# Keys packed and reversed by the norm itself, v's silu and the first quad's v conv moved into the turns

## The chip, the cores and the metric

The kernel runs on all eight cores of one Trainium2 chip, each on its own half sequence, with no traffic between cores. The metric is the device time of the slowest core in microseconds (us). One quad is four heads.

## What is computed

Three layers on four sequences of 256 tokens, 256 wide, in fp32: half an FFN with eight experts and a shared part, a linear-attention layer with 16 heads of 128, and the same FFN again. The change lies in the attention layer:

```python
q, k, v = (silu(short_conv(x @ W, conv)) for W, conv in ((Wq, conv_q), (Wk, conv_k), (Wv, conv_v)))   # 4 taps
q, k = l2norm(q), l2norm(k)                       # per head
beta = sigmoid(x @ Wb)
gexp = exp(-exp(A_log) * softplus(x @ Wf1 @ Wf2 + dt_bias))
# per token:
S = S * gexp_t
upd = (v_t - k_t . S) * beta_t
S = S + outer(k_t, upd)
o_t = (q_t . S) * Dk ** -0.5
# then
on = o * rsqrt(mean(o * o) + eps) * o_norm_w * silu(x @ Wg + bg)
out = on @ Wo
```

## The kernel before

Tokens are two chunks of 128. After `ffn(0)` comes `prepare()`, then four turns `turn(q)`, one for each quad, a tail for the last quad, and `ffn(1)`. A turn does the recurrence of quad q by seven levels of doubling (l = 0 to 6), with the heads in two pairs g. One level is a ring: DVE masks the products of `decayed` (PE, L1489) and transposes (`mask` L1122 to L1128, `turn_inverses` L1161); PE forms `product` (L1504); ACT copies it (`pcopy`, L619); PE forms `growth` (L1517); DVE subtracts it (`grow`, L1152; at l = 5 L1149 first). POOL multiplies the decays in (`level`, L494 and L497) and scales the keys (`scale_keys`, L518), ACT packs them for PE (`pack`, L726).

Into the same turn, quad q+1 is prepared: projections on PE (`item`: k, q and v L1600, g L1605, gate L1611), their copies and the first tap on ACT (`evacuate` L664 and L666), the other three taps on DVE (`conv`, L1203: six instructions for a name such as k0, three for each of its two heads), silu on ACT (`silu`, L738; v's in two halves, the second reversed, L735 and L736), the norms' sums on PE (sk, sq: L1626), the decays (`softplus`, `decays` L773), `norm` (L1224) and `set_up` (L1086, L1087). For q of 1 and more the output of quad q-1 is finished there too (`tail`): PE's L1581 multiplies by Wo and needs DVE's L1184 (`tail` step 5).

Order on each engine is that of the code. Three tables set it: `SCHEDULE` (for each level: the items that PE runs ahead of the growth, between its pairs, and behind), `LAST` for the last turn, and `PREPARE`. DVE's convs follow `CONVS`. Nothing is reordered by a scheduler; each wait is on a semaphore written by hand.

The names in the rows of the change section and below: nearly all buffers are parts of one tile, so they read "arena"; pb0 to pb7 are the PSUM banks. `kqs[0]`, `kqs[1]` hold k and q of the quad in preparation, `kr` its keys per chunk, the second chunk reversed, `krp` the packed keys, `kq` the keys and queries times their decays, `vs` v. `keys(q)` (ACT) copies `kqs[0]` into `kr` (L709) and into `krp` (L717). The item dg0 (PE, L1632) multiplies keys by queries for `set_diagonal` (DVE, L1095).

The weights `hw` of the k, q and v projections have one buffer. SP loads the next quad's into it (1536 KB) once PE has done the last item of the quad that used them:

```python
sp.wait_ge(S["pj_full"], ITEM_AT[q, "v1"] + 1)
head_projections(q + 2)
```

The first such load (q = -1) waits for `prepare`'s item v1, and turn 0's item k0 waits for the load (`head_in`).

## Time and profile before

| | us |
|---|---|
| median of 3 runs | 438.96 (438.86 to 442.84) |
| the profiled execution | 437.11 |
| its span on the slowest core (core 1) | 435.2 |
| spans of the eight cores | 425.5 to 435.2 |
| busy on core 1: PE, DVE, ACT, POOL | 376.7, 268.4, 190.3, 149.9 |

The busy times are averages over stages with different limits. By the first L1489 and L1095 of each turn, `prepare` runs from 108 to 142.8 us, turn 0 to 201.3, turn 1 to 259.9, turn 2 to 318.7, turn 3 and the tail to 373, and `ffn(1)` to the end. PE's busy time is modelled at its ends, so a stage has to be read from the waits in it.

### The profile page before, as it was taken

How to read it: one execution, taken by the hardware profiler on the slowest of the kernel's cores; microseconds unless marked ns; L12 is line 12 of the kernel's file. 1: busy time of each engine (PE TensorE's matmuls, PEld its weight loads, DVE VectorE, ACT ScalarE, POOL GpSimd, SP SyncE). 2: the span in 40 equal slices, each digit the busy share in tenths (PEclk: the TensorE clock that was granted, in tenths of full speed). 3: DMA queues.
4: the chain of work that ended last, by engine and by line, in shares of the span. 5: the costliest groups of instructions: out<-in, count | busy, mean ns of one | idle time of the engine just before them, and what ended most of it. 6: DMA issues, size and time to landing. Idle time of an engine off the chain costs nothing.

```text
span 435.2 us, 6510 instructions; the slowest of 8 cores (425.5 to 435.2 us)
## 1 busy us (share of the span) xinstructions
PE 376.7 (87%) x2210; PEld 317.5 (73%) x2210; DVE 268.4 (62%) x692; ACT 190.3 (44%) x397; POOL 149.9 (34%) x270
## 2 busy tenths in 40 slices
PE   5799999998881986699978799797888999899995
PEld 5677777776751975478867498786678887889983
DVE  4443444433589699947799687989676543433432
ACT  2111111111488776736638857467743656121100
POOL 8100000000003875644837439747369620000000
PEclk9969999999997799959989999989999999999999
DMA  6999960000013102101004020000078070000000
GB/s 164 300 314 333 305 192 0 2 0 0 3 35 134 26 0 83 64 1 50 24 2 147 1 69 30 0 2 1 2 217 290 3 158 0 2 0 2 2 0 12
DMA packets 13295, 32.28 MB, mean 74 GB/s; under 512 B 3408, under 2 KB 6864, under 8 KB 11728
## 3 DMA queue, kind: packets, MB, share of 16 engines
q1 hardware_dynamic: 13264, 31.88, 24.0%
q8 instruction: 18, 0.29, 0.3%
q14 instruction: 13, 0.11, 0.1%
HBM read 31.75 MB, written 0.13 MB: 73 GB/s over the span
## 4 chain that ended last, share of the span: by engine, by line
PE 56%; DVE 27%; ACT 8%; issue 3%; DMA 3%; POOL 1%; SPq 1%; POOLq 0%; ACTq 0%; DVEq 0%
DVE arena L1203 14%; PE pb L1407 7%; PE pb L1489 5%; PE pb L1600 4%; PE pb L1409 4%; PE pb L1373 3%; DVE arena L1161 3%; PE pb L1517 3%; DMA arena<-expert_w 3%; PE pb L1429 3%; PE pb L1394 3%; PE pb L1430 2%; PE pb L1303 2%; PE pb L1418 2%; PE pb L1417 2%
## 5 line engine op out<-in xcount | busy, mean ns | idle before, releaser
L1203 DVE SCALAR_TENSOR_TENSOR arena<-arena 128x256 f32<-128x256 f32 (+1 forms) x144 | 72.5, 573 | 13.3 <-ACT arena L666 13.3
L518 POOL TENSOR_TENSOR arena<-arena 128x256 f32<-128x256 f32 x56 | 41.7, 765 | 78.9 <-ACT arena L726 52.1
L1489 PE MATMUL pb<-arena 128*128 128x192 f32 x224 | 49.3, 347 | 1.1 <-POOL arena L497 1.1
L468 POOL TENSOR_TENSOR arena<-masks,arena 128x256 f32<-128x256 f32 x8 | 5.0, 644 | 117.7 <-DVE arena L1072 117.7
L494 POOL TENSOR_TENSOR arena<-arena 128x256 f32<-128x256 f32 x56 | 41.9, 747 | 7.6 <-PE pb L1489 7.4
L1504 PE MATMUL pb<-arena 128*128 128x128 f32 x192 | 30.7, 293 | 14.9 <-DVE arena L1161 14.7
L1600 PE MATMUL pb<-xnT,arena 128*128 128x256 f32 (+1 forms) x192 | 41.4, 364 | 1.2 <-ACT arena L666 0.5
L1504 PEld LDWEIGHTS pb<-arena 128*128 128x128 f32 x192 | 26.4, 200 | 21.6 <-issue 12.8
L1489 PEld LDWEIGHTS pb<-arena 128*128 128x128 f32 x224 | 37.9, 200 | 2.6 <-POOL arena L497 2.0
L1517 PE MATMUL pb<-arena 128*128 128x128 f32 x192 | 34.0, 294 | 6.5 <-ACT arena L619 6.4
L1407 PE MATMUL pb<-arena 128*128 128x256 f32 (+1 forms) x192 | 39.5, 328 | 0.0
L1517 PEld LDWEIGHTS pb<-arena 128*128 128x128 f32 x192 | 28.2, 195 | 12.8 <-ACT arena L619 11.6
L1600 PEld LDWEIGHTS pb<-xnT,arena 128*128 128x128 f32 x192 | 33.2, 200 | 5.4 <-ACT arena L666 0.7
L1407 PEld LDWEIGHTS pb<-arena 128*128 128x128 f32 x192 | 31.0, 191 | 3.1 <-issue 0.3
L497 POOL TENSOR_TENSOR arena<-arena 128x128 f32<-128x128 f32 x56 | 30.2, 540 | 0.0
L1152 DVE TENSOR_TENSOR arena<-arena,pb 128x256 f32<-128x256 f32 x48 | 19.4, 404 | 14.8 <-PE pb L1517 14.5
L597 ACT ACTIVATE arena<-pb 128x256 f32<-128x256 f32 x12 | 4.6, 384 | 52.8 <-PE pb L1409 52.8
L1161 DVE STREAM_TRANSPOSE arena<-arena 128x512 f32<-128x512 f32 x40 | 27.4, 693 | 0.0
L1303 PE MATMUL pb<-ones,ident_wide 128*128 128x128 f32 x186 | 24.5, 289 | 2.7 <-POOL ident_wide L433 2.7
L726 ACT COPY arena<-arena 128x256 f32<-128x256 f32 x48 | 19.5, 414 | 15.3 <-POOL arena L518 15.3
L664 ACT COPY arena<-pb 128x512 f32<-128x512 f32 (+1 forms) x24 | 12.5, 520 | 30.8 <-PE pb L1600 30.7
L1303 PEld LDWEIGHTS pb<-ones,ident_wide 128*128 128x128 f32 x186 | 23.4, 203 | 3.1 <-POOL ident_wide L433 2.7
(206 smaller groups left out, 758.1 us busy)
## 6 DMA issues: line engine op xcount, KB each, us to landing
arena<-expert_w SPq DMA_DIRECT2D x12, 1088.0 KB, 17.0
arena<-head_w SPq DMA_DIRECT2D x4, 1536.0 KB, 8.3
arena<-expert_scale SPq DMA_DIRECT2D x12, 320.0 KB, 13.0
arena<-gate_w SPq DMA_DIRECT2D x4, 514.0 KB, 3.7
arena<-out_w SPq DMA_DIRECT2D x4, 512.5 KB, 4.7
...
```

Source lines behind the costliest of these rows:

```text
L494: nc.gpsimd.tensor_tensor(k2[:, :, 0:2 * nb], k2[:, :, 0:2 * nb], first.unsqueeze(3).broadcast_to([P, 2, 2 * nb, m]), ALU.mult).then_inc(S ...
L497: nc.gpsimd.tensor_tensor(k2[:, :, 2 * nb:3 * nb], k2[:, :, 2 * nb:3 * nb], first[:, :, nb:2 * nb].unsqueeze(3).broadcast_to([P, 2, nb, m] ...
L518: nc.gpsimd.tensor_tensor(r2, r2, by.unsqueeze(3).broadcast_to([P, QH, nb, m]), ALU.mult).then_inc(S["kr_scaled"], 1)
L726: nc.scalar.copy(view(krp[l % 2][:, 2 * g, :], 0, (m, CHUNKS), (2 * m, P // m), (1, m)), earlier).then_inc(S["packed"], 1)
L1161: V.transpose(flat2(vw[q % 2][:, 1, units, :]), flat2(vw[q % 2][:, 0, units, :])).then_inc(VW_UPD[g], 1)
L1203: V.scalar_tensor_tensor(out=acc[z][:, h, :], in0=raw[z][:, h, i:i + width], scalar=small[:, hp, h, 4 * z + i:4 * z + i + 1], in1=acc[z][: ...
L1303: MM(pb[bank][:, 0:P], ident, ones[:, :], start=True, stop=True)
L1407: MM(o, weights(f, every, C_GU + kt * 384 + t * P, P), xe[g % 2][:, kt, col], start=kt == 0, stop=False)
L1489: last = MM(bank[:, hh].rearrange("p z (n m) -> p z n m", m=m), krp[l % 2][:, h, :], later, start=True, stop=True)
L1504: last = MM(pb[PR][:, :].rearrange("p (c h n m) -> p h c n m", c=CHUNKS, h=QH, m=m)[:, h], bt[:, h, :], earlier, start=True, stop=True)
L1517: last = MM(pb[DG[g]][:, 0:W].rearrange("p (c e n m) -> p e c n m", c=CHUNKS, e=2, m=m)[:, hh], pt[:, h, :], later, start=True, stop=True)
L1600: last = MM(bank[:, (h - 2 * hh) * width:(h - 2 * hh + 1) * width], hw[:, h, c:c + P], xnT[:, kt, T - width:T], start=kt == 0, stop=kt == ...
```

## The change

`norm` of the keys no longer writes `kqs[0]` in place: two `tensor_tensor` instructions, one for a chunk, write `kr`, the second reversed. `keys` is gone, and level 0's packed keys come from `pack`. `set_up` works from `kr`, for all four heads at once, in three instructions instead of four. v's silu of quad q moves from the turn before into turn q, level 3. The v items and convs of the next quad move from levels 2 and 3 to levels 4 and 5, and q0's conv from level 1 to 2. In `prepare`, the first quad's v items on PE move behind the first `decayed`, its v convs on DVE into levels 0 and 1 of turn 0, its v silu into level 3 of turn 0; turn 0's other convs go one level later. The waits on `kr_set` and `kr_made` become one wait on `kr_set`.

```diff
-SCHEDULE = [(["kt0", "g0"], ["g1"], ["k0"]), (["k1"], [], ["q0"]), (["q1"], [], ["v0"]), (["v1"], [], ["vt0"]),
-            (["vt1"], [], ["sk0", "sk1"]), (["sq0"], [], ["gt0"]), (["gt1"], [], ["dg0"])]
+SCHEDULE = [(["kt0", "g0"], ["g1"], ["k0"]), (["k1"], [], ["q0"]), (["q1"], [], []), ([], [], ["vt0", "v0"]),
+            (["vt1", "v1"], [], ["sk0", "sk1"]), (["sq0"], [], ["gt0"]), (["gt1"], [], ["dg0"])]
...
-PREPARE = ["k0", "k1", "q0", "q1", "g0", "g1", "v0", "v1", "sk0", "sk1", "sq0", "dg0"]
+PREPARE = ["k0", "k1", "q0", "q1", "g0", "g1", "sk0", "sk1", "sq0", "dg0", "v0", "v1"]
...
@@ ACT, pack @@
+                if l == 0:
+                    act.wait_ge(S["qk_made"], 2 * q + 1)
+                else:
+                    act.wait_ge(S["kr_scaled"], CHUNKS * (LEVELS * q + l))
...
@@ ACT, prepare @@
                 evacuate(-1, "g0")
                 silu(0, 0, kqs[0])
-                for name in ("g1", "v0"):
-                    evacuate(-1, name)
+                evacuate(-1, "g1")
                 silu(0, 1, kqs[1])
                 act.preload_act_table_set("natural_log_exp_and_others")
-                for name in ("v1", "sk0"):
+                softplus(-1, 0)
+                for name in ("sk0", "sk1", "sq0"):
                     evacuate(-1, name)
-                softplus(-1, 0)
-                evacuate(-1, "sk1")
                 for step in (1, 2):
                     softplus(-1, step)
-                evacuate(-1, "sq0")
+                for g in range(2):
+                    pack(0, 0, g)
                 decays(-1)
-                keys(0)
-
-                act.preload_act_table_set("silu_and_others")
-                silu(0, 2, vs)
-                act.preload_act_table_set("natural_log_exp_and_others")
...
@@ ACT, turn @@
+                    if l == 0 and q == 0:
+                        for name in ("v0", "v1"):
+                            evacuate(-1, name)
...
                     if l == 3:
                         act.preload_act_table_set("silu_and_others")
+                        silu(q, 2, vs)
                         if prep:
-                            for z in range(2):
-                                silu(hp, z, kqs[z])
+                            silu(hp, 0, kqs[0])
                     if l == 4:
                         if prep:
-                            silu(hp, 2, vs)
+                            silu(hp, 1, kqs[1])
...
                     if l == 6 and prep:
-                        keys(q + 1)
+                        for g in range(2):
+                            pack(q + 1, 0, g)
...
@@ DVE @@
+                for c in range(CHUNKS):
+                    kk = kr[q % 2][:, QH * c:QH * (c + 1), :]
+                    V.tensor_tensor(kq[q % 2][:, :, c, :], backward(kk) if c else kk, gk[:, c], ALU.mult)
+                V.tensor_tensor(kq[q % 2][:, :, 2, :], qq, gk[:, OUT], ALU.mult).then_inc(S["kr_set"], 1)
...
-            CONVS = {0: ["k0"], 1: ["k1", "q0"], 2: ["q1", "v0"], 3: ["v1"]}
+            CONVS = {0: ["k0"], 1: ["k1"], 2: ["q0", "q1"], 4: ["v0"], 5: ["v1"]}
+            FIRST_CONVS = {1: ["k0"], 2: ["k1", "q0"], 3: ["q1"], 4: ["v0"], 5: ["v1"]}
...
+                if z == 0:
+                    if hp >= 2:
+                        dve.wait_ge(S["pj_free"], ITEM_FREED[hp - 1, "kt0"])
+                    kk, rn = [v.rearrange("p (h c t) -> p c h t", h=QH, c=CHUNKS) for v in (kqs[0], flat2(acc[0]))]
+                    for c in range(CHUNKS):
+                        out_ = kr[hp % 2][:, QH * c:QH * (c + 1), :]
+                        last = V.tensor_tensor(backward(out_) if c else out_, kk[:, c], rn[:, c], ALU.mult)
+                    last.then_inc(S["qk_made"], 1)
+                    return
...
@@ DVE, prepare and turn @@
-                conv(-1, "v0")
                 next_beta()
-                conv(-1, "v1")
...
                     if prep and l == 6:
-                        set_up(q + 1, 0)
+                        set_up(q + 1)
                     if q >= 1 and l >= 1:
                         tail(q - 1, l - 1)
-                    if prep and l == 6:
-                        set_up(q + 1, 1)
...
+                    if q == 0 and l < 2:
+                        conv(-1, ("v0", "v1")[l])
@@ PE, prepare @@
                 for g in range(2):
                     decayed(0, 0, g)
+                for name in ("v0", "v1"):
+                    item(-1, name)
```

On PE, from the dg0 of `prepare` (L1632) into level 0 of turn 0. L1489 is `decayed`, L1605 the g items, L1600 the k, q and v items, L1504 `product`. Before:

```order
L1632 MATMUL pb<-arena 128x128 x4
L1489 MATMUL pb<-arena 128x3x64 x4
L1605 MATMUL pb<-arena 128x256 x2
L1489 MATMUL pb<-arena 128x3x64 x2
L1605 MATMUL pb<-arena 128x256 x2
L1489 MATMUL pb<-arena 128x3x64 x2
L1600 MATMUL pb<-xnT,arena 128x256 x4
L1504 MATMUL pb<-arena 128x2x64 x4
```

And now (line numbers of the changed file: L1625 is dg0, L1483 `decayed`, L1594 and L1599 the items, L1498 `product`):

```order
L1625 MATMUL pb<-arena 128x128 x4
L1483 MATMUL pb<-arena 128x3x64 x4
L1594 MATMUL pb<-xnT,arena 128x256 x8
L1599 MATMUL pb<-arena 128x256 x2
L1483 MATMUL pb<-arena 128x3x64 x2
L1599 MATMUL pb<-arena 128x256 x2
L1483 MATMUL pb<-arena 128x3x64 x2
L1594 MATMUL pb<-xnT,arena 128x256 x4
L1498 MATMUL pb<-arena 128x2x64 x4
```

The eight L1594 behind the first `decayed` are v0 and v1 of the first quad, which stood ahead of `prepare`'s sums before; the last four L1594 are turn 0's k0.

On DVE, the end of turn 1: from the norm of q in level 5 (L1224, now L1221) over `set_up` (L1086 and L1087, now L1073 and L1074) and the tail's step 5 (L1184, now L1170) to the diagonal of turn 2 (L1095, now L1081). Before:

```order
L1224 SCALAR_TENSOR_TENSOR arena<-arena 128x512
L1086 TENSOR_TENSOR arena<-arena 128x2x256
L1087 TENSOR_TENSOR arena<-arena 128x2x128
L1184 TENSOR_TENSOR arena<-arena 128x512
L1086 TENSOR_TENSOR arena<-arena 128x2x256
L1087 TENSOR_TENSOR arena<-arena 128x2x128
L1152 TENSOR_TENSOR arena<-arena,pb 128x2x2x64 x2
L1190 TENSOR_TENSOR x_res<-x_res,pb 128x256
L1095 TENSOR_TENSOR arena<-pb,anti_wide 128x512
```

And now:

```order
L1221 SCALAR_TENSOR_TENSOR arena<-arena 128x512
L1189 SCALAR_TENSOR_TENSOR arena<-arena 128x256 x6
L1073 TENSOR_TENSOR arena<-arena 128x4x128 x2
L1074 TENSOR_TENSOR arena<-arena 128x4x128
L1170 TENSOR_TENSOR arena<-arena 128x512
L1138 TENSOR_TENSOR arena<-arena,pb 128x2x2x64 x2
L1176 TENSOR_TENSOR x_res<-x_res,pb 128x256
L1081 TENSOR_TENSOR arena<-pb,anti_wide 128x512
```

The six L1189 are v1's conv; the tail's step 5, which stood behind the first half of `set_up`, now stands behind that conv and the whole of `set_up`.

## Rows read from the trace of the kernel before

**Rows 1.** The page, chain that ended last, lines by share.

```profile
DVE arena L1203 14%; PE pb L1407 7%; PE pb L1489 5%; PE pb L1600 4%; PE pb L1409 4%; PE pb L1373 3%; DVE arena L1161 3%; PE pb L1517 3%; DMA arena<-expert_w 3%; PE pb L1429 3%; PE pb L1394 3%; PE pb L1430 2%; PE pb L1303 2%; PE pb L1418 2%; PE pb L1417 2%
```

**Rows 2.** Timeline of DVE, `prepare`: start, us, engine, line [idle before, releaser].

```profile
130.65 4.82 DVE L1203 SCALAR_TENSOR_TENSOR arena<-arena 128x256 f32<-128x256 f32 x6
...
136.60 1.21 DVE L1218 SCALAR_TENSOR_TENSOR arena<-arena 128x1024 f32<-128x1024 f32 x1
```

**Rows 3.** Timeline of ACT, `prepare`.

```profile
125.96 0.84 ACT L666 ACTIVATE arena<-pb,arena 128x256 f32<-128x256 f32 x2
...
134.22 1.06 ACT L762 ACTIVATE arena<-arena 128x1024 f32<-128x1024 f32 x1
...
135.89 0.63 ACT L702 ACTIVATE arena<-arena 128x512 f32<-128x512 f32 x1
```

**Rows 4.** Timeline of PE, `prepare` and level 0 of turn 0.

```profile
123.45 3.72 PE L1600 MATMUL pb<-xnT,arena 128*128 128x256 f32 x16 [0.16 <-ACT arena L684]
...
140.73 2.05 PE L1632 MATMUL pb<-arena 128*128 128x128 f32 x8 [8.72 <-ACT arena L709]
142.57 2.77 PE L1489 MATMUL pb<-arena 128*128 128x192 f32 x8
...
148.61 1.89 PE L1600 MATMUL pb<-xnT,arena 128*128 128x256 f32 x8
```

**Rows 5.** DMA issues in 122 to 136 us and in 228 to 242 us, with us to landing.

```profile
arena<-head_w SPq DMA_DIRECT2D x1, 1536.0 KB, 8.3
...
arena<-head_w SPq DMA_DIRECT2D x1, 1536.0 KB, 7.2
```

**Rows 6.** Windows of 4 us: busy us of PE, PEld, DVE, ACT, POOL; granted clock; DMA.

```profile
136.00:140.00 4.00, 0.00 (x0) 0.00 (x0) 3.56 (x7) 2.67 (x7) 0.00 (x0) 0.50 0.00 0
...
188.00:192.00 4.00, 4.00 (x22) 3.36 (x19) 2.02 (x7) 2.30 (x6) 1.11 (x2) 0.50 0.01 2
...
224.00:228.00 4.00, 4.00 (x16) 3.32 (x15) 3.79 (x13) 0.29 (x1) 0.00 (x0) 0.57 0.00 0
```

**Rows 7.** Timeline of DVE, turn 0: `grow` of levels 1 and 5, the next diagonal.

```profile
155.24 0.41 DVE L1152 TENSOR_TENSOR arena<-arena,pb 128x256 f32<-128x256 f32 x1
...
189.27 0.45 DVE L1149 TENSOR_TENSOR arena<-arena,pb 64x64 f32<-64x64 f32 x2 [4.97 <-PE pb L1523]
...
201.36 0.69 DVE L1095 TENSOR_TENSOR arena<-pb,anti_wide 128x512 f32<-128x512 f32 x1 [1.60 <-PE pb L1632]
```

**Rows 8.** Timeline of DVE, turn 1, levels 1, 3, 5 and 6.

```profile
216.89 5.70 DVE L1203 SCALAR_TENSOR_TENSOR arena<-arena 128x256 f32<-128x256 f32 x12
...
232.80 0.41 DVE L1152 TENSOR_TENSOR arena<-arena,pb 128x256 f32<-128x256 f32 x1
...
235.87 5.08 DVE L1203 SCALAR_TENSOR_TENSOR arena<-arena 128x256 f32<-128x256 f32 x6
...
250.07 0.45 DVE L1149 TENSOR_TENSOR arena<-arena,pb 64x64 f32<-64x64 f32 x2 [3.73 <-PE pb L1523]
...
256.32 0.69 DVE L1086 TENSOR_TENSOR arena<-arena 128x512 f32<-128x512 f32 x1
```

**Rows 9.** L1203 by form, 216.8 to 222.6 us (level 1 of turn 1): busy, mean ns.

```profile
L1203 DVE SCALAR_TENSOR_TENSOR arena<-arena 128x128 f32<-128x128 f32 x6 | 3.4, 624 | 0.0
L1203 DVE SCALAR_TENSOR_TENSOR arena<-arena 128x256 f32<-128x256 f32 x6 | 2.4, 471 | 0.0
```

**Rows 10.** Timeline of ACT, turn 1, levels 3 to 5.

```profile
231.81 1.28 ACT L819 ACT_TABLE_LOAD   x1
233.11 1.58 ACT L738 ACTIVATE arena<-arena 128x1024 f32<-128x1024 f32 x2
...
240.98 0.63 ACT L735 ACTIVATE arena<-arena 128x512 f32<-128x512 f32 x1 [2.80 <-DVE arena L1203]
...
248.01 0.58 ACT L619 COPY arena<-pb 128x512 f32<-128x512 f32 x1
```

**Rows 11.** Timeline of PE, level 6 of turn 1.

```profile
256.70 1.89 PE L1581 MATMUL pb<-arena 128*128 128x256 f32 x8
```

More of the change, by code:

```diff
@@ L49 @@
 OUT_ACCS = (0, 1 + 2 * F)
-SCHEDULE = [(["kt0", "g0"], ["g1"], ["k0"]), (["k1"], [], ["q0"]), (["q1"], [], ["v0"]), (["v1"], [], ["vt0"]),
-            (["vt1"], [], ["sk0", "sk1"]), (["sq0"], [], ["gt0"]), (["gt1"], [], ["dg0"])]
-LAST = [(["kt0"], [], []), (["gt0"], [], []), (["gt1"], [], []), (["vt0"], [], []), (["vt1"], [], []),
+SCHEDULE = [(["kt0", "g0"], ["g1"], ["k0"]), (["k1"], [], ["q0"]), (["q1"], [], []), ([], [], ["vt0", "v0"]),
+            (["vt1", "v1"], [], ["sk0", "sk1"]), (["sq0"], [], ["gt0"]), (["gt1"], [], ["dg0"])]
+LAST = [(["kt0"], [], []), (["gt0"], [], []), (["gt1"], [], []), ([], [], ["vt0"]), (["vt1"], [], []),
         ([], [], []), ([], [], [])]
-PREPARE = ["k0", "k1", "q0", "q1", "g0", "g1", "v0", "v1", "sk0", "sk1", "sq0", "dg0"]
+PREPARE = ["k0", "k1", "q0", "q1", "g0", "g1", "sk0", "sk1", "sq0", "dg0", "v0", "v1"]
 def schedule(turn):
@@ L483, in level @@
                 if l == 0:
-                    pool.wait_ge(S["kr_set"], 2 * q + g + 1)
+                    pool.wait_ge(S["kr_set"], q + 1)
                 else:
@@ L505, in scale_keys @@
                 if l == 0:
-                    pool.wait_ge(S["kr_made"], CHUNKS * (q + 1))
+                    pool.wait_ge(S["kr_set"], q + 1)
                     pool.wait_ge(S["pj_full"], ITEM_AT[q - 1, "dg0"] + 1)
@@ L702, in evacuate @@
                         nc.scalar.activation(rn, rn, ACT.Exp, scale=-0.5).then_inc(S["rn_made"], 1)
-            def keys(q):
-                act.wait_ge(S["qk_made"], 2 * q + 1)
-                kk = kqs[0].rearrange("p (h c t) -> p c h t", h=QH, c=CHUNKS)
-                for c in range(CHUNKS):
-                    nc.scalar.copy(kr[q % 2][:, QH * c:QH * (c + 1), :], backward(kk[:, c]) if c else kk[:, c]
-                                   ).then_inc(S["kr_made"], 1)
-                if q:
-                    act.wait_ge(S["al_full"], lv(q - 1, LEVELS - 2, 1) + 1)
-                for c in range(CHUNKS):
-                    even = view(kk[:, c], (P - 2) * c, (T, QH), (2 - 4 * c, 64))
-                    nc.scalar.copy(krp[0].rearrange("p h (n s) -> p h n s", s=2)[:, :, :, c], even).then_inc(S["packed"], 1)
             def pack(q, l, g):
                 m = 1 << l
-                act.wait_ge(S["kr_scaled"], CHUNKS * (LEVELS * q + l))
+                if l == 0:
+                    act.wait_ge(S["qk_made"], 2 * q + 1)
+                else:
+                    act.wait_ge(S["kr_scaled"], CHUNKS * (LEVELS * q + l))
                 if lv(q, l, g) >= 4:
@@ L1073, in next_beta, with set_up @@
                                 ALU.mult).then_inc(S["beta2_made"], 1)
[L1075 to L1077 removed]
+            def set_up(q):
                 dve.wait_ge(S["qk_made"], 2 * q + 2)
[L1079 removed]
+                dve.wait_ge(S["ge_made"], QH * (q + 1))
                 if q >= 2:
                     dve.wait_ge(S["o1_full"], q - 1)
[L1083 to L1084 removed]
+                gk = ge.rearrange("p (h c t) -> p c h t", h=QH, c=CHUNKS)
                 qq = kqs[1].rearrange("p (h t) -> p h t", h=QH)
[L1086 to L1088 removed]
+                for c in range(CHUNKS):
+                    kk = kr[q % 2][:, QH * c:QH * (c + 1), :]
+                    V.tensor_tensor(kq[q % 2][:, :, c, :], backward(kk) if c else kk, gk[:, c], ALU.mult)
+                V.tensor_tensor(kq[q % 2][:, :, 2, :], qq, gk[:, OUT], ALU.mult).then_inc(S["kr_set"], 1)
             def set_diagonal(q):
@@ L1223, in norm @@
                 dve.wait_ge(S["rn_made"], 2 * hp + z + 1)
-                V.scalar_tensor_tensor(out=kqs[z], in0=kqs[z], scalar=float(P) ** -0.5 if z else 1.0,
+                if z == 0:
[7 more added lines that the diff above has]
+                    return
+                V.scalar_tensor_tensor(out=kqs[z], in0=kqs[z], scalar=float(P) ** -0.5,
                                        in1=flat2(acc[z]), op0=ALU.mult, op1=ALU.mult).then_inc(S["qk_made"], 1)
@@ L1249, in prepare @@
                 norm(0, 1)
-                for g in range(2):
-                    set_up(0, g)
+                set_up(0)
                 first_level(0)
@@ L1271, in turn @@
                             norm(q + 1, g)
+                    if q == 0 and l < 2:
+                        conv(-1, ("v0", "v1")[l])
                     if prep:
-                        for name in CONVS.get(l, []):
+                        for name in (CONVS if q else FIRST_CONVS).get(l, []):
                             conv(q, name)
@@ L1473, in decayed @@
                 if l == 0:
-                    pe.wait_ge(S["kr_set"], 2 * q + g + 1)
+                    pe.wait_ge(S["kr_set"], q + 1)
                 else:
@@ L1661, in prepare @@
                 token_weights()
-                for name in ("g0", "g1", "v0", "v1"):
+                for name in ("g0", "g1"):
                     item(-1, name)
```

13 lines of the change are left out of this document (2 added, 11 removed).

## The prediction

> **What bounds the kernel now.** I read the chain that ended last first: the largest line in it is DVE's conv, L1203, with 14% of the span [rows 1], so DVE is on the path between the FFNs. Then the waits of DVE in each turn, because a turn is not bound by one engine. Up to level 4 DVE is full of convs and PE waits for it; at level 5 DVE itself stands, 4.97 us in turn 0 and 3.73 us in turn 1 [rows 7, 8]. The change moves the two v convs from the full levels to the empty ones. What is to be asked is which ring ends last once they are gone, and what hangs behind their new place. Last I read the granted clock: it fell to half where PE had stood in `prepare`, in levels 5 and 6 of turn 0, and before turn 1's level 3 [rows 6].
>
> The sums are made against the profiled execution, 437.11 us (span 435.2 and 1.9 around it); the median of the three runs is 438.96, so 1.9 above, and a difference is carried over as it is.
>
> **Prepare.** ACT loses v's two evacuations ahead of the softplus, each 1.3 us (a copy of 0.5 and L666's 0.84), and sq0's two steps now come ahead of it, 1.2 us (from L762's end at 135.3 to L702's at 136.5) [rows 3]. So the softplus ends at 135.3 - 2.6 + 1.3 = 134.0. DVE no longer has v1's conv there (4.82 us, beside POOL) and can start L1218 at 134.0 in place of 136.60 [rows 2]: 2.6 us earlier. dg0, 2.05 us on PE [rows 4], stood between `set_up` and `decayed` because it waited for ACT's copies; now it needs only the norms and is over first. Since `set_up` now waits for all four decays, I book 1.2 of it. `decayed` starts at 142.6 - 3.8 = 138.8. norm and `set_up` have the same work as before: two instructions of half the length for one, reversed access included, and three for four; I take 0.1 us more for the norm (bounds -0.1 and 0.3).
>
> **The wait that the change adds.** That gain does not get out of level 0. Behind `decayed` (2.77 us, to 141.5) PE now runs v0 and v1, 16 passes: 3.5 us by the row at full clock, 7 at half [rows 4]. PE stood before, as in the row of 136 to 140 us [rows 6], and I take the clock to come back part of the way through: v1 ends at 146 (bounds 145 and 148.5). Only then does SP issue the load of the next quad's projection weights, which turn 0's k0 waits for. (Behind SP's wait stand only the loads for turn 1 and the gate's, which wait for later items anyway.) Before, v1 was over at 127.2 and the load had landed long before 148.61, where k0 ran [rows 4]. A load takes 7.2 to 8.3 us from its issue [rows 5]. k0 starts at 146 + 8 = 154 (152.2 to 156.8). `product` of level 1 is behind k0 on PE, `pcopy` behind k0's evacuation and the softplus on ACT. From k0's start to level 1's `grow` at 155.24 [rows 7] it took 6.6 us, of which 0.9 was k0's conv on DVE, now behind; so `grow` comes at 154 + 5.7 = 159.7, 4.5 us late. PE stands about 5 us for the load, so k0 and `product` probably run at half clock: up to 1.7 more, I take 1.2.
>
> **Rest of turn 0.** From level 1's `grow` to level 2's is DVE's part of the ring, 3.1 us (from 232.80 to 235.87 [rows 8]), and the convs. They were k1 and q0, 2.4 and 3.4 [rows 9]; now v1 and k0, 4.8 alone and, with the 1.8 that POOL's work cost q0, 6.6. Level 2's `grow` was at 155.24 + 3.1 + 5.6 = 163.9 and comes at 159.7 + 3.1 + 6.6 = 169.4. From there DVE has less to do (no v1 of 4.6 to 5.1) and ACT's list decides. Level 3, from `pcopy` to `pcopy`: copy and pack 0.9, table load 1.3, v's silu 1.1, k's 1.0 (L738 was two silus in 1.58), vt0's copy 0.5, v0's evacuation 1.3, a square 1.0, pack 0.3, waits for PE's v0 0.9: 8.3. Level 4: copy and pack 0.9, vt1's copy and v1's evacuation 1.8, a wait for PE 0.4, then the stretch that took 7.0 us in turn 1 (240.98 to 248.01 [rows 10]) less v's silu 1.1 and the tail's and the gate's 1.6, plus q's silu 0.5: 8.2 with rounding. Level 5's `grow` comes 2.1 after its `pcopy` (248.01 and 250.07 [rows 8, 10]). With 4.1 from level 2's `grow` to level 3's `pcopy`: 169.4 + 4.1 + 8.3 + 8.2 + 2.1 = 192.1, against 189.27. Behind it: masks and norms 4.8, v1's conv 2.4 (POOL is quiet there), `set_up` 2.0, so `decayed` of turn 1 at 201.3. Before, the same stretch took 12.1 us, at half clock and with ACT's copies; it ends at 201.3 too. With the half clock at k0, turn 0 is 1.2 us late.
>
> **Turns 1 and 2.** Here no load is late. Level 1 of turn 1: only k1 (2.4 for 5.7), so level 2's `grow` comes at 220.0 (conv start 216.9 [rows 8], then 2.4 and the tail's copy 0.6). DVE's part of the ring 3.1 and 1.0 over PE give `pcopy` of level 3 at 224.1; its list 9.1 (8.3 with the tail's copy and a longer wait), level 4's list 9.3 (with the tail and the gate's silu): `pcopy` of level 5 at 242.5 and `grow` at 244.6, 5.5 us ahead of 250.07 [rows 8]. q0 and q1, at most 3.4 each beside POOL, fit below ACT's list. Then the bill: PE's L1581 waits for DVE's L1184, which now stands behind v1's conv and the second half of `set_up` (L1086 of 0.69 and L1087, 1.0 together [rows 8]). From `grow` to L1581 it took 256.70 - 250.07 = 6.6 [rows 8, 11]; now 6.6 + 2.4 + 1.0 - 0.3 = 9.7 or, with the norm, 9.8. L1581 starts at 254.4 in place of 256.7, and growth, dg0 and `decayed` follow it as before: 2.3 us gained. But PE is through its work ahead of L1581 at 256.7 - 5.5 = 251.2 and stands 3.2 us. Half clock over L1581 and what follows costs 1.5 (the row of 224 to 228 us [rows 6] is such a stretch). I take 1.5 us gained a turn, 3.0 in the two; bounds 0.3 loss and 2.4 gain each.
>
> If that conv met POOL's work it would cost what v1's costs now, 5.08 in place of 2.4 [rows 8], and the turn would gain nothing. By the Trainium skill, SBUF — State Buffer, "Who interferes with whom", a DVE instruction with two inputs in SBUF and a GpSimd instruction that reads SBUF hold each other off for a whole instruction; by this the trace's 624 ns for the 128-wide conv against 471 ns for the 256-wide one [rows 9] is such waiting, and the rule gives the conv 2.4 in level 5 and 5.1 beside POOL.
>
> **What costs nothing.** The last turn has no convs; vt0 waits for v's silu on ACT, which ends before PE gets there: 0 (up to 0.5). The second FFN's first four expert loads now wait for v's silu in turn 3, some 20 us later; that FFN takes the other four experts first, so the cover is 40 us and more. If it were gone, four loads of 1088 KB would be on the path.
>
> **Sum.** Turn 0 +1.2, turns 1 and 2 -3.0: -1.8 us. 437.11 - 1.8 = 435.3 for a profiled execution and **437.2 us** as a median. A measurement of this kernel can tell about 1% (4.4 us) from no change.
>
> **Rival A: the gains reach the end.** k0 starts at 152.2 and at full clock, turn 0 ends 2 to 3 us early, L1581 comes without half clock, and ACT's lists are shorter than I add up, 1 us in each turn: -2.5 - 2 x 3.4 = -9.3 at its best, some 431 at its middle (438.96 - 8). For it speaks that the convs do leave the full levels; against it the late load, which needs only the order in the text and a duration in the rows.
>
> **Rival B: slower.** One mechanism, PE's standing: for the load at turn 0 and for L1184 in turns 1 and 2. v1 runs wholly at half clock and ends at 148.5, k0 starts at 156.8 (+2.8), half clock costs the full 1.7 (+0.5), and levels 5 and 6 of turn 0 run at half clock as in the rows [rows 6] (+2.2 as against turn 1's 9.9 us). Turn 0 is then 6.7 us late, turns 1 and 2 lose 0.3 each: +7 at worst, 441.5 at the middle. It decides from 149 us on for the end of v1. For it: the half clock in the windows of 136 and 188 us [rows 6] came after just such waits. Against: with v's items in levels 3 and 4, PE is busier there than it was.
>
> **Rival C: not on the path.** If the load were issued earlier or its wait hidden behind DVE's masks, turn 0 alone would gain 4.5 us: 432.7. The order of PE's queue speaks against it.
>
> **Chances.** The forecast's own case, 434.7 to 440: 0.48. A and C together, below 434.6: 0.35. B, above 440: 0.17, of which more than 1% above 438.96 (443.3) 0.08. The range 431 to 442 leaves out about 2 in 10: the best of A and the worst of B. Faster by over 1%: 0.35; within 1%: 0.57; slower: 0.08.
>
> **What would show it.** In the profile after, L1594's k0 of turn 0 starts a good 7 us after v1's last L1594, released by a DMA; the first `decayed` stands near 139. Level 5's first L1135 of turn 1 comes 5 us earlier in its turn, DVE's six L1189 end there in 2.4 us, and PE waits for L1170 ahead of the Wo product. Turns 1 and 2 are 56 to 58.5 us where they were 58.6. The prediction is wrong if k0 does not wait, or if level 3 and 4 in turns 1 and 2 are not as long as ACT's list.

## The result and the profile after

The changed kernel takes 443.09 us, median of 20 runs, where the kernel before takes 438.21 on the same chips (20 runs): ratio 1.0108, 95% interval 1.0085 to 1.0132. It is 1.1% slower. Medians are of all executions of a kernel; ratios leave out those in which some cores ran at a lower clock than the rest. The prediction was 437.2 us and a range of 431 to 442, so it missed, and on the other side of no change.

The first thing to read is the list of cores, here its line of the slowest, after. The page and all rows below without a core are of core 4, the slowest.

```profile
span 439.3 us, 6504 instructions; the slowest of 8 cores (431.2 to 439.3 us)
...
core 4: 439.3 us, clock 0.949
```

The rows ahead of the prediction are of the slowest core before, core 1. Core 4's first FFN ends 2.9 us later than that core's did (111.0 us against 108.1), so 2.9 is taken off when times from the start are compared. To get rid of this and of the choice of a core, I measured stages on every core, from one landmark to the next: the end of the first FFN, the diagonal (L1081, L1095 before) that opens each turn, the end of attention. These are medians of the eight cores, with the range in brackets, worked out from the timelines of one profiled execution each:

```
us                  prepare  turn 0             turn 1             turn 2             turn 3
before              34.7     54.0 (53.2-58.6)   57.1 (57.1-60.2)   61.8 (58.7-61.9)   54.2
after               30.4     68.0 (65.0-70.1)   57.8 (56.1-58.0)   57.5 (55.4-58.1)   54.2
```

So `prepare` gained 4.3 us, turns 1 and 2 together 3.6 us (turn 1 lost 0.7, turn 2 gained 4.3), and turn 0 lost 14. It is also seen that the core whose rows I had, core 1, was the odd one in turn 0: 58.6 us, where the seven others took 53.2 to 55.8. Most of this lies behind level 5's `grow`: from there to the next diagonal core 1 took 12.1 us [rows 7] and the seven others 8.5, as core 2 does here (kernel before):

```profile
187.57 0.45 DVE L1149 TENSOR_TENSOR arena<-arena,pb 64x64 f32<-64x64 f32 x2 [3.37 <-PE pb L1523]
...
196.10 0.69 DVE L1095 TENSOR_TENSOR arena<-pb,anti_wide 128x512 f32<-128x512 f32 x1 [1.20 <-PE pb L1632]
```

In that stretch core 1 was at half clock; these are the windows around the one of [rows 6]:

```profile
184.00:188.00 4.00, 3.55 (x12) 2.30 (x12) 0.31 (x1) 2.96 (x6) 1.20 (x2) 0.50 0.00 0
...
192.00:196.00 4.00, 4.00 (x20) 3.71 (x20) 3.19 (x9) 0.00 (x0) 2.43 (x3) 0.50 0.00 0
```

Chain that ended last, after, answering to [rows 1]:

```profile
DVE arena L1189 9%; PE pb L1401 7%; PE pb L1483 5%; PE pb L1594 4%; PE pb L1403 4%; DMA arena<-expert_w 3%; PE pb L1511 3%; PE pb L1367 3%; PE pb L1423 3%; PE pb L1388 3%; PE pb L1424 2%; DVE arena L1147 2%; PE pb L1297 2%; PE pb L1412 2%; 
```

The conv (L1189, L1203 before) fell from 14% to 9% of the chain and the time still rose: what left it was replaced. Timeline of PE in `prepare` and level 0 of turn 0, answering to [rows 4]:

```profile
142.48 2.93 PE L1483 MATMUL pb<-arena 128*128 128x192 f32 x8 [0.99 <-DVE arena L1074]
145.21 3.85 PE L1594 MATMUL pb<-xnT,arena 128*128 128x256 f32 x16
...
156.32 3.44 PE L1594 MATMUL pb<-xnT,arena 128*128 128x256 f32 x8 [4.04 <-DMA arena<-head_w]
```

`decayed`, then v0 and v1, then k0 7.3 us after v1's end, released by the DMA and at half clock (3.44 us, 1.89 in [rows 4]). The windows of 4 us show the clock (the number after POOL's), answering to [rows 6]:

```profile
152.00:156.00 4.00, 0.28 (x2) 0.00 (x0) 3.42 (x9) 0.47 (x2) 2.10 (x4) 0.99 1.01 378
156.00:160.00 4.00, 3.68 (x12) 3.11 (x13) 0.00 (x0) 0.20 (x1) 0.00 (x0) 0.59 0.03 8
...
172.00:176.00 4.00, 0.64 (x4) 0.52 (x4) 4.00 (x12) 0.00 (x0) 2.13 (x5) 1.00 0.00 0
176.00:180.00 4.00, 2.49 (x10) 2.19 (x10) 4.00 (x11) 1.88 (x3) 0.84 (x2) 0.55 0.00 0
180.00:184.00 4.00, 4.00 (x18) 3.88 (x18) 3.85 (x14) 2.56 (x5) 2.18 (x5) 0.60 0.00 0
```

In the first of them PE stands and the DMA queues move 378 GB/s, the late load. At 172 us DVE is full and PE stands for it; it comes back at half clock and keeps it for over 4 us more:

```profile
175.36 0.68 PE L1498 MATMUL pb<-arena 128*128 128x128 f32 x4 [4.14 <-DVE arena L1147]
176.88 1.19 PE L1498 MATMUL pb<-arena 128*128 128x128 f32 x4 [0.83 <-DVE arena L1147]
```

The same four passes take 0.68 us and then 1.19. ACT, which had its own list to get through in this level, now waits twice for PE:

```profile
183.83 0.58 ACT L679 COPY arena<-pb 128x512 f32<-128x512 f32 x1 [1.43 <-PE pb L1611]
...
185.56 0.59 ACT L664 COPY arena<-pb 128x512 f32<-128x512 f32 x1 [1.14 <-PE pb L1594]
```

DVE in turn 0, answering to [rows 7]:

```profile
163.78 0.42 DVE L1138 TENSOR_TENSOR arena<-arena,pb 128x256 f32<-128x256 f32 x1 [8.05 <-PE pb L1511]
...
167.17 6.49 DVE L1189 SCALAR_TENSOR_TENSOR arena<-arena 128x256 f32<-128x256 f32 x12
...
197.74 0.45 DVE L1135 TENSOR_TENSOR arena<-arena,pb 64x64 f32<-64x64 f32 x2 [2.47 <-PE pb L1517]
```

DVE waits 8.05 us for level 1, then works through v1's and k0's convs. In turn 1, answering to [rows 8, 11], level 5's `grow` and what follows it:

```profile
250.51 0.45 DVE L1135 TENSOR_TENSOR arena<-arena,pb 64x64 f32<-64x64 f32 x2 [3.18 <-PE pb L1517]
...
255.38 2.46 DVE L1189 SCALAR_TENSOR_TENSOR arena<-arena 128x256 f32<-128x256 f32 x6
257.75 1.28 DVE L1073 TENSOR_TENSOR arena<-arena 128x512 f32<-128x512 f32 x2
...
259.56 0.68 DVE L1170 TENSOR_TENSOR arena<-arena 128x512 f32<-128x512 f32 x1
```

```profile
260.30 2.43 PE L1575 MATMUL pb<-arena 128*128 128x256 f32 x8 [2.99 <-DVE arena L1170]
```

The conv, the set-up and L1170 stand in a row, and PE waits 2.99 us for the last.

### The profile page after: what moved, and what is told of

Read it like the earlier page. It is cut to its first block, busy times and chain, and to the rows that moved or that the text cites. A ratio compares the mean times of both kernels' runs of the same rounds, so it can differ in the third digit from the quotient of the medians.

```text
span 439.3 us, 6504 instructions; the slowest of 8 cores (431.2 to 439.3 us)
## 1 busy us (share of the span) xinstructions
PE 378.3 (86%) x2210; PEld 319.6 (73%) x2210; DVE 258.8 (59%) x692; ACT 183.5 (42%) x387; POOL 142.0 (32%) x270
## 4 chain that ended last, share of the span: by engine, by line
PE 52%; DVE 24%; ACT 11%; DMA 5%; issue 5%; POOL 1%; SPq 1%; ACTq 0%; DVEq 0%; POOLq 0%
DVE arena L1189 9%; PE pb L1401 7%; PE pb L1483 5%; PE pb L1594 4%; PE pb L1403 4%; DMA arena<-expert_w 3%; PE pb L1511 3%; PE pb L1367 3%; PE pb L1423 3%; PE pb L1388 3%; PE pb L1424 2%; DVE arena L1147 2%; PE pb L1297 2%; PE pb L1412 2%; PE pb L1575 2%
## 5 line engine op out<-in xcount | busy, mean ns | idle before, releaser
L518 POOL TENSOR_TENSOR arena<-arena 128x256 f32<-128x256 f32 x56 | 39.7, 729 | 88.9 <-ACT arena L716 54.1
L1189 DVE SCALAR_TENSOR_TENSOR arena<-arena 128x256 f32<-128x256 f32 (+1 forms) x144 | 61.5, 496 | 8.9 <-ACT arena L666 8.9
L1483 PE MATMUL pb<-arena 128*128 128x192 f32 x224 | 50.2, 352 | 3.7 <-DVE arena L1074 2.5
L1594 PE MATMUL pb<-xnT,arena 128*128 128x256 f32 (+1 forms) x192 | 40.5, 358 | 5.3 <-DMA arena<-head_w 4.0
L1511 PE MATMUL pb<-arena 128*128 128x128 f32 x192 | 35.0, 301 | 9.4 <-ACT arena L619 9.3
L1483 PEld LDWEIGHTS pb<-arena 128*128 128x128 f32 x224 | 38.7, 203 | 5.5 <-DVE arena L1074 3.0
L494 POOL TENSOR_TENSOR arena<-arena 128x256 f32<-128x256 f32 x56 | 39.1, 698 | 9.6 <-PE pb L1483 9.5
L1594 PEld LDWEIGHTS pb<-xnT,arena 128*128 128x128 f32 x192 | 32.6, 197 | 9.9 <-issue 4.3
L1401 PE MATMUL pb<-arena 128*128 128x256 f32 (+1 forms) x192 | 39.5, 328 | 0.0
L1498 PE MATMUL pb<-arena 128*128 128x128 f32 x192 | 28.7, 283 | 8.8 <-DVE arena L1147 8.3
L1498 PEld LDWEIGHTS pb<-arena 128*128 128x128 f32 x192 | 25.5, 194 | 13.2 <-issue 9.2
L716 ACT COPY arena<-arena 128x256 f32<-128x256 f32 x56 | 22.5, 417 | 28.3 <-POOL arena L518 28.3
L497 POOL TENSOR_TENSOR arena<-arena 128x128 f32<-128x128 f32 x56 | 28.3, 505 | 0.0
L597 ACT ACTIVATE arena<-pb 128x256 f32<-128x256 f32 x12 | 4.6, 384 | 52.8 <-PE pb L1403 52.8
L1403 PE MATMUL pb<-arena 128*128 128x256 f32 (+1 forms) x96 | 23.5, 326 | 0.0
```

The lines of the kernel that those rows point to most:

```text
L494: nc.gpsimd.tensor_tensor(k2[:, :, 0:2 * nb], k2[:, :, 0:2 * nb], first.unsqueeze(3).broadcast_to([P, 2, 2 * nb, m]), ALU.mult).then_inc(S ...
L497: nc.gpsimd.tensor_tensor(k2[:, :, 2 * nb:3 * nb], k2[:, :, 2 * nb:3 * nb], first[:, :, nb:2 * nb].unsqueeze(3).broadcast_to([P, 2, nb, m] ...
L518: nc.gpsimd.tensor_tensor(r2, r2, by.unsqueeze(3).broadcast_to([P, QH, nb, m]), ALU.mult).then_inc(S["kr_scaled"], 1)
L1189: V.scalar_tensor_tensor(out=acc[z][:, h, :], in0=raw[z][:, h, i:i + width], scalar=small[:, hp, h, 4 * z + i:4 * z + i + 1], in1=acc[z][: ...
L1401: MM(o, weights(f, every, C_GU + kt * 384 + t * P, P), xe[g % 2][:, kt, col], start=kt == 0, stop=False)
L1403: last = MM(o, weights(f, every, C_QB + t * P, P), aw[g % 2][:, col], start=False, stop=True)
```

## The experiments

Two theories on turn 0 were open. L: the late load makes it long. D: DVE has the first quad's two v convs there on top of its own. All stages are medians of eight cores as above, from one profiled execution each, and ratios are to the kernel before on the same chip.

**load_ready.** The changed kernel, with the second quad's weights loaded early into room of their own:

```diff
+            sp.wait_ge(S["ffn_over"], 1)
+            sp.wait_ge(S["head_in"], 16)
+            for h in range(QH):
+                sp.dma_start(hw1[h], head_w[1][:, h, 0:C_F2]).then_inc(S["head_in"], 16)
```

> The changed kernel, with one thing else: the second quad's k, q and v projection weights have room of their own (in uu, krt, state, oT and sqo, all unused until turn 1) and are loaded when the first FFN is over, four loads of 393 KB, so turn 0's k0 no longer waits for v1. Theory L (the late load makes turn 0 long): PE's wait of 4.0 to 6.7 us for the load goes and k0 runs at full clock (1.9 in place of 3.5 us), so turn 0 is 60 to 63 us where the changed kernel has 65 to 70, and the whole is 5 to 7 us faster than the changed kernel, about 437. Theory D (turn 0 is long because DVE now also has the first quad's v convs in levels 0 and 1, each 4.8 to 6.5 us with its neighbour): PE's wait for the load turns into a wait for DVE at level 2, and turn 0 loses less than 2 us. Prepare stays 30.4, turns 1 and 2 stay 57.5.

433.84 us, ratio 0.9921 (0.9883 to 0.9959). Turn 0 fell from 68.0 to 60.1 us (58.7 to 62.9); k0 ran in 1.89 us on all eight cores. Theory L holds for 7.9 us of the 14, with turn 0 at the short end of its 60 to 63. By the two ratios the whole is some 8 us faster than the changed kernel, more than the 5 to 7 expected. Turns 1 and 2 were 57.3 and 57.9.

**v_items_back.** v's projections and evacuations in `prepare`, the convs still in turn 0:

```diff
-PREPARE = ["k0", "k1", "q0", "q1", "g0", "g1", "sk0", "sk1", "sq0", "dg0", "v0", "v1"]
+PREPARE = ["k0", "k1", "q0", "q1", "g0", "g1", "v0", "v1", "sk0", "sk1", "sq0", "dg0"]
...
-                    if l == 0 and q == 0:
-                        for name in ("v0", "v1"):
-                            evacuate(-1, name)
```

> The changed kernel with v's two projections of the first quad and their evacuations back in prepare, where they stood before; v's convs stay in turn 0's levels 0 and 1. ACT gets 2.6 us back ahead of the softplus, so prepare is 32 to 33.5 us (30.4 in the changed kernel); the load is early again. Theory L: turn 0 60 to 62, sum 4 to 5 us better than the changed kernel, about 438.5. Theory D: turn 0 66 or more, so the sum is 1 us better or worse than it.

433.65 us, ratio 0.9902 (0.9869 to 0.9935). `prepare` 33.4, turn 0 56.2 (55.2 to 58.9), below what either theory had said (60 to 62, or 66 and more). I had left out that the items stand in PE's own queue ahead of turn 0's level 0: they cost 3.9 us there beyond the load (60.1 to 56.2), and 2.8 in `prepare` (30.6 to 33.4).

**v_back.** The convs go back too:

```diff
                     square(0, z)
+                conv(-1, "v0")
                 next_beta()
+                conv(-1, "v1")
                 norm(0, 0)
...
-            FIRST_CONVS = {1: ["k0"], 2: ["k1", "q0"], 3: ["q1"], 4: ["v0"], 5: ["v1"]}
+            FIRST_CONVS = CONVS
```

> The changed kernel with all that concerns the first quad's v but its silu back in prepare: the two projections, their evacuations and both convs. Turn 0's convs are then those of turns 1 and 2. The rest of the change (packed keys, set-up by chunk, v's silu and later convs in the turns) stays. Prepare 33.5 to 34.5 us. Both theories give a short turn 0, 52 to 54 us (as the seven cores of the kernel before that took 53.2 to 55.8), with turns 1 and 2 at 57.5: 9 to 12 us less than the changed kernel, 431 to 434, which is 1 to 1.5% faster than the kernel before. If turn 0 stays above 58, something else of the change (v's silu in level 3, v0 and v1 of the next quad in levels 3 and 4) makes it long, which would be a third theory. With the two other runs it gives the shares: what load_ready gains is the load's, what this run gains above v_items_back is the two convs'.

427.61 us, ratio 0.9781 (0.9741 to 0.9820), 2.2% faster than the kernel before and better than the 431 to 434 expected. `prepare` 33.5, turn 0 51.0 (50.7 to 51.3), turns 1 and 2 56.7 and 57.6. In `prepare` the convs cost 0.1 us, in turn 0 5.2. So D holds beside L: the 17.0 us of turn 0 above this run are 7.9 for the load, 3.9 for the items and 5.2 for the convs, each measured with those named behind it still in place. The convs' part includes clock: in the changed kernel, load_ready and v_items_back all eight cores run at half clock around level 3 of turn 0, behind a wait of PE for DVE of 4.14 or 4.15 us, as in the row above; in v_back none does.

**warm_in_wait.** The changed kernel with dummy matmuls in the wait for the load:

```diff
+                    if q == 0 and l == 0:
+                        warm(30, PR)
                     for name in behind:
                         item(q, name)
```

> The changed kernel with 30 dummy matmuls of 128 columns (3.6 us at full clock by the 0.12 us that 128 columns take) on PE in turn 0 between the g items and k0, in the 4.0 to 6.7 us in which PE waits for the load. If half clock after that wait costs what I took (k0 3.5 us where it would be 1.9, product too), turn 0 is 1.5 to 2 us shorter on every core and the whole about 441.5. If the half clock there is not on the path or comes from something else, no change; where the matmuls run at half clock themselves they take 7 us and the wait is overrun by up to 3 us: slower.

441.55 us, ratio 1.0123 (1.0060 to 1.0185), no difference from the changed kernel's 1.0108 in the time of the whole. In the stages, turn 0 is 66.5 us (65.8 to 68.0) in place of 68.0 (65.0 to 70.1); the ranges overlap, and the profiled execution, at 437.60 us, was this kernel's fastest. PE on core 4:

```profile
146.83 6.86 PE L1297 MATMUL pb<-ones,ident_wide 128*128 128x128 f32 x60
154.29 1.97 PE L1594 MATMUL pb<-xnT,arena 128*128 128x256 f32 x8 [0.60 <-DMA arena<-head_w]
```

k0 runs at full clock (1.97 for 3.44). The half clock at k0 is worth some 1.5 us in k0's own row; that it shortens turn 0 by as much is likely, not shown. My filler was mis-sized: 30 matmuls are 60 passes here and took 6.86 us, not 3.6; on six of the eight cores they ended behind the load's landing, which takes from the gain.

**before_load_ready.** The same early load, in the kernel before, as a control of load_ready.

> Control: the kernel before with the second quad's projection weights in room of their own, loaded when the first FFN is over, the same edit as in load_ready. In the kernel before the load had landed long before k0 of turn 0, so if load_ready's gain (turn 0 from 68 to 60) came from the end of k0's wait and not from moving 1.5 MB of traffic away from level 0, this run is the kernel before: 437 to 439, ratio 0.997 to 1.003, turn 0 53 to 58. If moving the traffic itself helps, it is 2 us or more faster.

437.40 us, ratio 0.9982 (0.9952 to 1.0011), turn 0 54.2 us: nothing. So the edit by itself gains nothing where k0 has no wait, and what load_ready gained belongs to the late load. It doesn't part the wait from the traffic of 1.5 MB in level 0, since the kernel before has its load in `prepare`. This run shows another thing: turn 1 took 57.1 on four cores and 61.8 or 61.9 on the four others, with the same instructions. In windows of about 4 us the four short ones kept a granted clock of 1.00 all through, and the four long ones fell to about 0.6 in two places.

**keys_only.** The kernel before with the first half of the change alone: packed keys from the norm, set-up by chunk, no copies. Items, convs and silus as before.

```diff
-                V.scalar_tensor_tensor(out=kqs[z], in0=kqs[z], scalar=float(P) ** -0.5 if z else 1.0,
+                    for c in range(CHUNKS):
+                        out_ = kr[hp % 2][:, QH * c:QH * (c + 1), :]
+                        last = V.tensor_tensor(backward(out_) if c else out_, kk[:, c], rn[:, c], ALU.mult)
```

> The kernel before with the first half of the change alone: the norm writes the keys packed and backward, set-up by chunk for all heads, no copies by ScalarE. Order of the items, convs and silus as before. My step: the copies' end (dg0 and decayed need the norms only) is worth 1.2 us in prepare, and ahead of each later quad's first decayed 1 to 3 us in turns 0, 1 and 2 where PE stood for them; 4 to 7 us faster than the kernel before, 431 to 434. Rival: the keys were hidden and v_back's 10 us come from the other half, v's silu and convs in later levels: then this run is within 2 us of the kernel before, 436 to 438, and turns 1 and 2 keep 57 to 62 us.

438.91 us, ratio 0.9987 (0.9948 to 1.0026): the rival, and not my step's 4 to 7 us. `prepare` is 33.5 on every core, 1.2 less, as booked; turn 0 is 53.7 (51.8 to 57.7), as before within its spread. Turns 1 and 2 spread from 58.1 to 61.9 us over the cores, and I draw nothing from them.

**turns_only.** The other half alone, with keys copied as before:

```diff
-SCHEDULE = [(["kt0", "g0"], ["g1"], ["k0"]), (["k1"], [], ["q0"]), (["q1"], [], ["v0"]), (["v1"], [], ["vt0"]),
-            (["vt1"], [], ["sk0", "sk1"]), (["sq0"], [], ["gt0"]), (["gt1"], [], ["dg0"])]
+SCHEDULE = [(["kt0", "g0"], ["g1"], ["k0"]), (["k1"], [], ["q0"]), (["q1"], [], []), ([], [], ["vt0", "v0"]),
+            (["vt1", "v1"], [], ["sk0", "sk1"]), (["sq0"], [], ["gt0"]), (["gt1"], [], ["dg0"])]
...
-            CONVS = {0: ["k0"], 1: ["k1", "q0"], 2: ["q1", "v0"], 3: ["v1"]}
+            CONVS = {0: ["k0"], 1: ["k1"], 2: ["q0", "q1"], 4: ["v0"], 5: ["v1"]}
```

> The kernel before with the other half of the change alone, of turns 0 to 3: v's items, evacuations and convs one to two levels later, v's silu in its own turn's level 3 (the first quad's too), q0 and q1 in level 2. Keys are still copied by ScalarE, prepare keeps v's items and convs. keys_only alone measured no gain (0.9987) and v_back, both halves, 0.9781. If the halves add up, this run is 0.979: about 429.5, with prepare 34 and turns 1 and 2 at 57 to 58. If the halves need one another (copies behind the now longer list of ScalarE, PE standing for them ahead of dg0), it gains less than half of that: 434 and above, turns 59 to 61.

427.70 us, ratio 0.9800 (0.9758 to 0.9841). Within the intervals the halves add up: v_back's gain is the order of the turns, and the keys' part shows in the time of neither run. Which of the moves of items, convs and silus gives it wasn't tried one by one. `prepare` 34.7, turns 0 to 2 50.2, 55.2 and 55.1 us. The turns are shorter here than in v_back, and one reason is in the rows: here half of the set-up stands behind L1179 (L1170 in v_back), and PE waits 1.84 us for it in most turns where it waited 2.98. But this profiled execution took 424.05 us, the fastest of the six, so the stages look better than the median does, and whether this eats the keys' 1.2 us is not shown.

**fill_level6.** v_back, with dummy matmuls where L1575 waits in turns 1 and 2:

```diff
                 if s == 6:
 
+                    if q < NQ - 2:
+                        warm(18, PR)
                     pe.wait_ge(S["on_made"], n)
```

> v_back with 18 dummy matmuls of 128 columns (2.2 us at full clock) on PE in the 2.98 us in which L1575 waits in turns 1 and 2. If it is PE's standing that lets the clock fall (on core 1 of v_back L1575 took 3.78 us after that wait, on core 6 1.99 us after the same wait), all cores keep the full clock here and have turns of about 55.1 in turn 1: the slowest core gains up to 3 us in each of the two turns, the whole 3 to 5 us faster than v_back, about 423. If the clock falls for another reason, turns stay as spread as they are (55.1 to 58.3) and the time is v_back's within 1 us.

428.16 us, ratio 0.9749 (0.9714 to 0.9784), as v_back. The filler took 4.18 us and overran the wait, so it decides nothing.

**fill_shorter.** The same with 11 dummy matmuls.

> As fill_level6, with 11 dummy matmuls in place of 18. In fill_level6 the 18 ran as 36 passes and took 4.18 us on core 6 (I had taken half of that), so they overran the wait of 2.98 us by about 1.2 us and no verdict on the clock was possible. 11 take 2.55 us at full clock and fit. If standing for L1170 is what costs the clock in level 6, no core has half clock there, turn 1 is 55.1 us on nearly all (in v_back four of eight cores had 56.4 or more beside 55.1 on two), and the whole is 2 to 4 us faster than v_back's 427.6. If the clock falls mostly from other waits (level 2's, level 5's list on ScalarE), turns stay spread as in v_back and the time stays within 1.5 us of 427.6.

427.72 us, ratio 0.9757 (0.9713 to 0.9801), as v_back again. The traces say more. v_back's L1575 on core 1 and on core 6, turn 1:

```profile
244.32 3.78 PE L1575 MATMUL pb<-arena 128*128 128x256 f32 x8 [2.99 <-DVE arena L1170]
```

```profile
241.91 1.99 PE L1575 MATMUL pb<-arena 128*128 128x256 f32 x8 [2.98 <-DVE arena L1170]
```

After the same wait, one core runs it at half clock and the other at full; turn 1 is 58.2 us on the first and 55.1 on the second. Over eight cores and two turns of v_back, L1575 waited those 2.98 us in 11 of 16 cases, and in 7 of the 11 it took 2.40 to 3.78 us; the 5 with a shorter wait (up to 1.07 us) took 1.99 or 2.00. With the filler no core and turn has more than 2.00; this is core 3:

```profile
246.64 1.99 PE L1577 MATMUL pb<-arena 128*128 128x256 f32 x8 [0.54 <-DVE arena L1170]
```

So standing there is what costs the clock there. The time doesn't move all the same, and the traces of this one execution show two reasons. The first is where the clock falls one level earlier: in the 5 cases with the shorter wait in v_back, and in 4 of 16 here, all in turn 2. That same core 3 is one of them, at half clock behind a wait of 1.28 us for ScalarE's L619:

```profile
292.14 0.49 PE L1511 MATMUL pb<-arena 128*128 128x128 f32 x2 [1.28 <-ACT arena L619]
```

```profile
294.00:298.00 4.00, 4.00 (x20) 3.39 (x19) 3.38 (x11) 1.24 (x4) 1.59 (x3) 0.53 0.01 2
```

There PE comes late to L1577 anyway, and the filler is only in the way:

```profile
303.33 2.62 PE L1297 MATMUL pb<-ones,ident_wide 128*128 128x128 f32 x22
```

These four turns took 57.8 to 59.1 us, the five of v_back 56.2 to 57.6. The second reason is not the clock. In turn 1 no core with the filler is at half clock in any window, and still five cores take 56.2 to 56.5 us and three take 55.1. On the five the convs of q in level 2 cost 1.3 us more on DVE; these are core 1 and core 7:

```profile
215.87 4.47 DVE L1189 SCALAR_TENSOR_TENSOR arena<-arena 128x128 f32<-128x128 f32 x12
```

```profile
211.06 3.20 DVE L1189 SCALAR_TENSOR_TENSOR arena<-arena 128x128 f32<-128x128 f32 x12
```

POOL scales keys (L518) beside them, in 1.28 us on core 1 and 2.27 on core 7: on each core one of the two engines pays. In v_back it is the same at full clock: 56.4 us with 4.47 and 55.1 with 3.20.

**tail_first.** v_back with the wait itself taken away, not filled: L1170 ahead of the set-up, v1's conv between the two `grow` of level 6.

```diff
-            CONVS = {0: ["k0"], 1: ["k1"], 2: ["q0", "q1"], 4: ["v0"], 5: ["v1"]}
+            CONVS = {0: ["k0"], 1: ["k1"], 2: ["q0", "q1"], 4: ["v0"]}
...
-                    if prep and l == 6:
-                        set_up(q + 1)
                     if q >= 1 and l >= 1:
                         tail(q - 1, l - 1)
+                    if prep and l == 6:
+                        set_up(q + 1)
                     for g in range(2):
+                        if prep and l == 6 and g == 1:
+                            conv(q, "v1")
                         if l >= 1:
                             grow(q, l, g)
```

> v_back with VectorE's order changed in levels 5 and 6 of turns 1 and 2: the earlier quad's gate product, L1170, comes ahead of the set-up, and v1's conv comes between the two grow instructions of level 6, in place of both standing ahead of L1170. Theory (PE's L1575 waits 2.98 us for L1170 behind conv and set-up, and then runs at full or at half clock): the wait goes, decayed comes about 2.2 us earlier in each of turns 1 and 2 on cores that kept the full clock, and 3 us more on those that fell to half; turns 1 and 2 go from 55.1 to 58.3 to 53 to 55 us, the whole 5 to 8 us faster than v_back, about 421. Turn 0 stays at 50.7 to 51.3. Rival: conv and set-up have to be done anyway and the set-up's end decides when decayed starts; with the conv now ahead of the second grow VectorE is only late elsewhere: within 2 us of v_back.

425.19 us, ratio 0.9673 (0.9635 to 0.9711). Turns 1 and 2 are 53.9 and 53.2 us, 2.8 and 4.4 less than in v_back; turn 0 is 53.3, 2.3 more. The theory holds for the two turns. The whole is some 5 us below v_back and not 421, because turn 0 pays, which I had expected to stay at 50.7 to 51.3.

**tail_first_late.** The same with the condition `q >= 1`, turn 0 as in v_back (v1's conv in its level 5).

> tail_first with VectorE's new order of levels 5 and 6 in turns 1 and 2 alone; turn 0 has v_back's order back (v1's conv behind the norms in level 5). In tail_first turn 0 took 52.4 to 54.3 us where v_back had 50.7 to 51.3, since VectorE has no wait there that the moved conv could fill. If that is so, turn 0 is 50.7 to 51.3 again, the rest as in tail_first (turns 1 and 2 at 53 and 52.3 on most cores), and the time is 2 us below its 425.2: 423, some 3.7% faster than the kernel before. Rival: turn 0's length comes back as half clock in turn 1 (tail_first's core 0 and 4 took 57.4 and 56.8 there) and the whole stays at 425.

422.51 us, ratio 0.9662 (0.9625 to 0.9699): 3.4% faster than the kernel before, the best version here. Turn 0 is back at 51.2 (50.8 to 51.4), turns 1 and 2 at 54.1 and 53.6. The ratio moved by less than its interval from tail_first's, so between forecast and rival the time doesn't decide; the stages show both (turn 0 -2.1, turns 1 and 2 together +0.6). Level 6 of turn 1 on core 6:

```profile
243.95 1.89 PE L1577 MATMUL pb<-arena 128*128 128x256 f32 x8
...
247.01 1.52 PE L1485 MATMUL pb<-arena 128*128 128x192 f32 x8
```

PE has no wait there on any core, and `decayed` follows 3.1 us later.

## Why the prediction was wrong

**Right.** `prepare`: -3.8 forecast, -4.3 measured; the first `decayed` was put at 138.8 and came at 142.48 - 2.9 = 139.6. The added wait: v1's end 146 (measured 149.06 - 2.9 = 146.2), k0 at 154 (153.4), at half clock, level 1's `grow` at 159.7 and 1.2 for the clock (160.9). Turns 1 and 2: level 5's `grow` 43.07 us into turn 1 on core 4, 5.6 earlier than in [rows 7, 8] (5.5 forecast); PE's L1575 2.5 earlier (2.3 forecast), behind the 2.99 us for L1170 that I had put at 3.2. v1's conv in level 5, with no POOL instruction beside it, took 2.46 us where beside POOL's work it took 5.08 [rows 8]. The Trainium skill, SBUF — State Buffer, "Who interferes with whom", has a DVE instruction with two SBUF inputs contend with a GpSimd instruction that reads SBUF; the trace agrees.

**Partly luck.** Turns 1 and 2 together measured -3.6, forecast -3.0. But the forecast took 1.5 off each turn, from the 58.6 us of core 1, and by the medians turn 1 is 0.7 longer (57.1 before) and turn 2 4.3 shorter (61.8 before). Core 1 was not the usual core here either: 1.5 above the median in turn 1, 3.0 below it in turn 2. In the sum this nearly cancels.

**Wrong: the term "turn 0 +1.2".** It held the gain of `prepare`, so by stages it said 34.7 + 58.6 + 1.2 = 94.5 us for both. Measured were 98.4, against 88.7 before: +9.7. Two errors add up.

The larger, 4.6 us, is the base. I took turn 0 before from core 1, the slowest core of that execution, which ran at half clock for 12 us in levels 5 and 6 (the windows from 184 to 196 us all have the 0.50 of [rows 6]). I then let those slow levels absorb the late load: "before, the same stretch took 12.1 us, at half clock"; "it ends at 201.3 too". Seven of eight cores had no such thing to give back: 8.5 us for that stretch, 53.2 to 55.8 for turn 0. The 3 us that I found behind level 5's `grow` were core 1's to give, not the change's.

The other 3.9 us are in levels 1 to 6. From the end of the first FFN, by the medians, level 1's `grow` comes at 53.2 us (52.8 forecast with the clock's share), so the wait for the load was sized right. Level 5's `grow` comes at 87.4 (85.2), and turn 1's diagonal at 98.5 (94.5). On core 4 the first loss is in level 3: the wait of 4.14 us for DVE, with the two convs, brings half clock at 176 to 184 us, and ACT's list from `pcopy` to `pcopy` takes 9.9 us (178.10 to 188.01) where I had 8.3, with 1.43 and 1.14 of waiting for PE where I had 0.9. Level 4's list took 7.7; I had 8.2, though its terms add up to 7.9. The second loss is behind level 5's `grow`, put at 9.2 us: four cores took 9.7, and four were at half clock there and took 11.2 to 11.4. I had counted the half clock once, at k0. Where the load took longer than the 8 us of the sum it was worse still: on core 1 it took 9.7 us, PE waited 6.67 us, and turn 0 was 70.1. load_ready shows the price of the whole: turn 0 is 7.9 us shorter without a wait of 4.0 to 6.7.

**Rival B** was nearest to the mechanism, PE's standing for the load and for L1170, with half clock in levels 5 and 6 of turn 0 on four cores; I gave it too little. The two v convs were priced in the sum that it starts from, but the half clock in level 3 behind the wait for them was in no case. Its deciding point (v1's end from 149 us on) was wrong, since v1 ended at 146.2 and the time still rose. **Rival C** said that without the late load turn 0 gains 4.5 us; it gained 7.9. That the v convs would leave full levels was true of turns 1 and 2 only. Of turn 0 the run v_back says that the whole move of the first quad's v bought 3.1 us of `prepare` (33.5 to 30.4) for 17.0 of turn 0, while the convs had been free where they stood.

**Open** is why two cores with the same wait of 2.98 us come out of it at different clocks, and what decides which of the 57 and 62 us turns a core of the kernel before gets. Open too is which of DVE and POOL gets ahead in level 2, and so where the 1.3 us go.
